# A turn of the row maxima one score pair later, in a Macaron block on one Trainium2 core

## The chip, the cores and the metric

The kernel runs on one core of one Trainium2 chip. The metric is device time in microseconds (us) of one execution; lower is better.

## The reference

Four batches of 512 tokens with 128 channels go through three residual parts: half a feed-forward network, attention, half the same network again.

```python
x = x + 0.5 * ffn(layernorm(x))
x = x + attn(layernorm(x))
x = x + 0.5 * ffn(layernorm(x))

def attn(x):                                  # 16 heads of 8 channels
    q, k, v = split(x @ w_attn + b_attn)      # by heads: (b, h, t, d)
    a = softmax(where(causal, q @ k.T / sqrt(8), -inf))
    return (a @ v).reshape(b, t, c) @ w_proj + b_proj
```

The network, `ffn`, has 512 hidden channels, a GELU, and weights to which products of 16 tokens of the batch itself are added. All arithmetic is float32.

## The kernel before

Every engine has its program, written out by hand; the order on an engine is the order in its program, and semaphores tie the engines together. The 16 heads of a batch are four quads of four heads. A quad of a batch is a group here: group t = 4*b + j for quad j of batch b, 16 groups in all.

A group goes through two rounds of scores. In the first, `S0` to `S9` (`scores`, L978), TensorE multiplies q by k into a bank of PSUM, query rows on the partitions; VectorE adds the causal mask and takes the (negative) maximum of each row (`maxima`, L1315, with a short read of the accumulator behind each). Ten chunks hold the 40 causal blocks of a quad: four chunks of 512 columns, four of 384 + 128, two of 256 + 256. When all ten are done, GpSimd splits the maxima into three bfloat16 terms (`split_max`, L594 to L600), and the turn `M` (`max_transposes`, L1020) transposes them on TensorE. ScalarE copies the result to SBUF (`max_rows`, L758, tile `nmaxT`), and two small DMAs of SP (`load_max`, L462) put it beside q as three more rows. In the second round, `E0` to `E9` (L1002), TensorE computes the scores again, now keys on the partitions and with the maxima added by the extra rows, and ScalarE takes the exponential of each chunk (`exps`, L749). GpSimd zeroes the masked triangles (L619), and the turns `V0` to `V4` (`pv`, L1036) multiply by v, with a column of ones for the denominators. Every second group ScalarE copies the result out (`y_out`, L787, "the y copy" below), `Y` (L1046) transposes it back to rows, ScalarE copies that (`yq_rows`, L797) and it is normalised. Once a batch, `YT` (L1053) transposes the normalised rows and `PROJ` (L1063) multiplies by the projection.

The groups are pipelined. In step t TensorE has the first scores of group t, each chunk beside the same chunk of the second scores of group t-2, `M` of group t-1, V of group t-3, and `Y`, `YT`, `PROJ` of older ones (`LATER`, L306). The order of the turns within a step stands in four strings (L298 to L301), one for each quad: `FIRST` for j = 0, `ODD` for 1 and 3, `THIRD` for 2. `YT` stands in FIRST and `PROJ` in THIRD, but they do something only from batch 2 on; steps 0 to 3 are batch 0, 4 to 7 batch 1, and steps 8 to 15 run in a loop over batches 2 and 3. In steps 1 and 2, turns of the first network and the q, k and v of the last two batches stand between the score chunks as well (L1138 to L1145). Step 16 and 17 finish the last two groups and lead into the second network.

The first scores, `M`, `Y`, `YT` and `PROJ` share a ring of four PSUM banks (`TURNS`, L313): a turn takes the bank of the turn four places ahead of it, and `ring_before` (L342) makes it wait until that one's reader is done. For a score chunk that is its maxima (semaphore `s_max`), for `M` ScalarE's copy (`mT_ok`), for `Y` and `YT` theirs (`yq_ok`, `yT_ok`). The second scores rotate through three other banks, so a chunk waits for the exponential three chunks ahead (`exp_done`).

ScalarE's order in a step is written in `attention` (L809): two exponentials, `yq_rows` in odd steps, two exponentials, the copy of the maxima, two exponentials, `proj_rows` or `proj_out`, four exponentials, the y copy in even steps. The exponentials of step 2 are written apart (L824 to L828). SP's queue issues, in each step, the loads of the next group's q and k (`load_quad`, L456) and then the DMAs of the maxima.

Of the kernel before, what the change touches and what calls it, by code (L numbers as in the profile page):

```python
# [37 lines left out]
def macaron_program(nc, x, w_attn, b_attn, w_proj, b_proj, W1, b1, W2, b2, scale, out):  # L38
# [6 lines left out]
    QUADS = NH // 4  # L45
# [12 lines left out]
    with ExitStack() as ctx:  # L58
# [172 lines left out]
        def need(eng, s, value):  # L231

            if isinstance(value, int) and value <= 0:
                return
            eng.wait_ge(s, value)
# [17 lines left out]
        def back(b, j, n):  # L253

            b2, j2 = (b, j - n) if j >= n else (b - 1, j - n + QUADS)
            if j2 < 0:
                b2, j2 = b2 - 1, j2 + QUADS
            if isinstance(b2, int) and (b2 < 0 or b2 >= B):
                return None
            return b2, j2  # L260
# [29 lines left out]
        def e_bank(j, c):  # L290

            return e_ps[:, (E_CHUNKS * j + c + j // 2) % 3, :]
# [2 lines left out]

        EVEN = "S0 S1 V0 S2 S3 V1 M S4 S5 V2 S6 S7 V3 S8 S9 V4"  # L298
        ODD = "S0 S1 V0 Y S2 S3 V1 M S4 S5 V2 S6 S7 V3 S8 S9 V4"
        FIRST = "S0 S1 V0 S2 S3 V1 M S4 S5 YT V2 S6 S7 V3 S8 S9 V4"  # L300
        THIRD = "S0 S1 V0 S2 S3 V1 M S4 S5 PROJ V2 S6 S7 V3 S8 S9 V4"  # L301
        STEPS = [order.split() for order in (FIRST, ODD, THIRD, ODD)]

        V_PARTS = ((0, 0, 256), (0, 256, 512), (1, 128, 512), (2, 256, 512), (3, 384, 512))
# [394 lines left out]
        def _(act):  # L699
# [28 lines left out]
            def qk(b, sides=(0, 1)):  # L728

                for n, src, split, sent, parts, full, bias, scaled in (  # L730
                        (0, q_ps[b], q_split, q_sent, qp, qf, bqs[:, 0:1], SCALE),
                        (1, k_ps[b], k_split, k_sent, kp, kf, b_cols[:, HB + 1:HB + 2], 1.0)):
                    if n not in sides:
                        continue
                    act.wait_ge(qk_done, 2 * b + n + 1)

                    need(act, split, 3 * (b - 1))
                    need(act, sent[b % 2], b // 2 * SENT)
                    act.activation(full[:, b % 2, :], src, ACT.Identity, bias=bias, scale=scaled).then_inc(qk_evac, 1)  # L739
                    act.activation(parts[:, b % 2, 0, :], src, ACT.Identity, bias=bias, scale=scaled  # L740
                                   ).then_inc(qk_evac, 1)

            def exps(b, j, chunks):
                t = 4 * b + j

                need(act, pv_done, t - 1)
                for c in chunks:
                    act.wait_ge(e_done, E_CHUNKS * t + c + 1)
                    act.activation(PT[:, j % 2, c * 512:(c + 1) * 512], e_bank(j, c), ACT.Exp  # L749
                                   ).then_inc(exp_done, 1)  # L750

            def max_rows(b, j):
                act.wait_ge(mT_done, 4 * b + j + 1)
                at = back(b, j, 2)
                if at:
                    act.wait_ge(m_in[at[1]], 32 * (at[0] + 1))
                bank = ring_bank(b, j, "M").bitcast(BF16)
                act.activation(nmaxT[:, j % 2, :], bank[0:12, 0:T], ACT.Copy).then_inc(mT_ok, 1)  # L758
# [49 lines left out]

            def attention(b, steps=range(QUADS)):  # L809
                for j in steps:  # L810
                    for n, step, args in ((2, exps, (range(0, 2),)), (QUADS, yq_rows, ()), (2, exps, (range(2, 4),)),
                                          (1, max_rows, ()), (2, exps, (range(4, 6),)), (QUADS + 1, proj_rows, ()),
                                          (QUADS + 3, proj_out, ()), (2, exps, (range(6, 10),)),
                                          (3, y_out, ())):
                        at = back(b, j, n)
                        if step is yq_rows:
                            if at and j % 2 == 1 and not (isinstance(b, int) and b == B):
                                step(*at)
                        elif step in (proj_rows, proj_out):
                            if at and j == (0 if step is proj_rows else 2):  # L820
                                step(at[0])
                        elif at and not (step is y_out and at[1] % 2 == 0):
                            step(*at, *args)
            exps(0, 0, range(0, 1))  # L824
            qk(B - 1, (1,))
            exps(0, 0, range(1, 4))
            max_rows(0, 1)
            exps(0, 0, range(4, 10))  # L828
            attention(0, [3])
            attention(1)  # L830
            with act.Fori(2, B) as b:
                attention(b)
# [596 lines left out]
```

## Time and profile before

| | us |
|---|---|
| median of 3 runs | 226.02 (225.61 to 228.81) |
| the profiled execution | 225.41 |
| its span, first to last instruction | 223.7 |

The profiled execution's own time is 1.7 us longer than its span: what lies around the first and the last instruction. Sums are made against 225.41, and the median of the runs is 0.61 above that. In the rows below, PE is TensorE, PEld its weight loads, DVE VectorE, ACT ScalarE, POOL GpSimd, and SPq the DMA issues of SP. A line of the program is given as L and its number. Busy shares are averages over the whole span; stalls are the idle time in square brackets, with the instruction that ended them.

### The profile page before, as it was taken

The numbers are of one execution on the slowest core, as the hardware profiler recorded it, in microseconds if no ns is written. First come the engines' busy times: TensorE is split into PE (matmuls) and PEld (weight loads), VectorE is DVE, ScalarE is ACT, GpSimd is POOL, SyncE is SP. The second block draws the span as 40 slices with busy tenths as digits, with TensorE's granted clock in tenths as the row PEclk, the third lists the DMA queues.
The fourth block names the chain that finished last, engine by engine and source line by source line (L and its number), as shares of the span: only waits on it lengthen the run. The fifth ranks groups of instructions, "written<-read, shape, count | busy, mean of one in ns | idle before, by whom it ended". The sixth has DMA issues, their size and how long they took to land.

```text
span 223.7 us, 5944 instructions
## 1 busy us (share of the span) xinstructions
PE 201.9 (90%) x1755; PEld 104.8 (47%) x1755; DVE 187.8 (84%) x770; ACT 146.3 (65%) x264; POOL 110.6 (49%) x217
## 2 busy tenths in 40 slices
PE   4899999999966989999989899899899899999993
PEld 1568757546413233424333344333333345489763
DVE  4599969879978999999999989999989957838511
ACT  2262562540578788879879789789789896931440
POOL 3445301182395686686537547645657768303000
PEclk9999999999999799999999999999999999999999
DMA  5623039645044223362202202210200050023311
GB/s 179 185 79 98 17 111 299 187 139 206 0 146 146 70 75 126 110 197 73 63 14 75 74 7 73 71 56 23 67 1 2 3 176 17 1 98 80 108 50 47
DMA packets 20899, 19.86 MB, mean 89 GB/s; under 512 B 2062, under 2 KB 19852, under 8 KB 20876
## 3 DMA queue, kind: packets, MB, share of 16 engines
q1 hardware_dynamic: 20048, 19.04, 27.2%
q10 hardware_dynamic: 828, 0.53, 0.8%
q8 instruction: 12, 0.20, 0.4%
q14 instruction: 11, 0.09, 0.1%
HBM read 12.00 MB, written 7.37 MB: 87 GB/s over the span
## 4 chain that ended last, share of the span: by engine, by line
PE 56%; DVE 18%; issue 10%; ACT 5%; POOL 4%; DMA 3%; DVEq 1%; ACTq 1%; POOLq 0%
PE PS L927 11%; PE PS L905 11%; PE PS L1036 9%; DVE PS L1315 8%; PE PS L978 7%; DVE nmax L1315 6%; PE PS L1002 4%; PE PS L893 3%; DMA scale_bc<-in_L_ffn_scale 3%; PE PS L1063 2%; PE PS L941 2%; PE PS L1020 2%; PE PS L958 1%; ACT qf L739 1%; PE PS L1053 1%
## 5 line engine op out<-in xcount | busy, mean ns | idle before, releaser
L1315 DVE CUSTOM_DVE_ANT_0 PS<-PS,causal 128x512 f32<-128x512 f32 (+3 forms) x256 | 116.1, 528 | 6.7 <-PE PS L978 6.5
L749 ACT ACTIVATE PT<-PS 128x512 f32<-128x512 f32 x160 | 86.3, 593 | 8.8 <-PE PS L1002 7.3
L619 POOL TENSOR_SCALAR_AFFINE_SELECT PT<-PT 128x512 f32<-128x512 f32 x64 | 39.6, 641 | 32.6 <-ACT PT L749 32.3
L978 PE MATMUL PS<-kb,qb 48*128 48x512 bf16 (+3 forms) x256 | 52.1, 303 | 4.0 <-DVE nmax L1315 2.0
L1036 PE MATMUL PS<-PT,v_st 128*32 128x256 f32 (+2 forms) x640 | 50.7, 393 | 2.9 <-ACT yT_raw L787 2.2
L1002 PE MATMUL PS<-qb,kb 51*128 51x128 bf16 (+3 forms) x256 | 51.4, 303 | 0.3 <-ACT PT L749 0.2
L978 PEld LDWEIGHTS PS<-kb,qb 48*128 48x128 bf16 x256 | 17.7, 94 | 40.2 <-DVE nmax L1315 21.1
L1315 DVE DVE_READ_ACCUMULATOR2_ANT nmax<- 128x1 f32 x256 | 36.4, 142 | 0.0
L927 PEld LDWEIGHTS PS<-w2e,hT 128*128 128x128 f32 x256 | 30.2, 192 | 2.2 <-issue 2.1
L927 PE MATMUL PS<-w2e,hT 128*128 128x128 f32 x256 | 31.2, 276 | 0.0
L532 POOL TENSOR_TENSOR rstd<-var_eps,mhalf 128x4 f32<-128x4 f32 x12 | 12.3, 1026 | 35.0 <-DVE var_eps L1196 31.9
L905 PE MATMUL PS<-xT,w1e 128*128 128x512 f32 x64 | 29.5, 599 | 0.0
L725 ACT ACTIVATE hT<-PS,b_cols 128x512 f32<-128x512 f32 x32 | 21.7, 688 | 11.0 <-PE PS L905 10.3
L1036 PEld LDWEIGHTS PS<-PT,v_st 128*32 128x32 f32 x640 | 13.1, 108 | 21.4 <-issue 15.9
L1002 PEld LDWEIGHTS PS<-qb,kb 51*128 51x128 bf16 x256 | 17.6, 94 | 7.6 <-ACT PT L749 3.0
L1206 DVE TENSOR_SCALAR xn<-x_sb,mv,rstd 128x128 f32<-128x128 f32 x48 | 14.4, 376 | 2.9 <-POOL rstd L532 2.7
L905 PEld LDWEIGHTS PS<-xT,w1e 128*128 128x128 f32 x64 | 11.4, 190 | 11.4 <-issue 10.7
L714 ACT ACTIVATE xT<-PS 128x512 f32<-128x512 f32 x8 | 4.8, 596 | 15.3 <-PE PS L893 15.3
L758 ACT ACTIVATE nmaxT<-PS 12x512 bf16<-12x512 bf16 x16 | 9.3, 583 | 5.4 <-PE PS L1020 5.2
L1257 DVE SCALAR_TENSOR_TENSOR x_sb<-PS,x_sb 128x512 f32<-128x512 f32 x8 | 5.5, 686 | 8.7 <-PE PS L927 8.7
L1189 DVE BATCH_NORM_STATS2 stats<-x_sb 128x6 f32<-128x128 f32 x48 | 10.4, 279 | 1.8 <-DMA x_sb<-in_L_attn_x 1.6
L1243 DVE SCALAR_TENSOR_TENSOR w2e<-even_bc,odd_s,w2T 128x128 f32<-128x128 f32 x28 | 10.5, 442 | 0.0
(106 smaller groups left out, 206.9 us busy)
## 6 DMA issues: line engine op xcount, KB each, us to landing
even_bc<-even_rows SPq DMA_DIRECT2D x7, 512.0 KB, 3.7
qb<-q_rows SPq DMA_DIRECT2D x32, 96.0 KB, 2.3
kb<-k_rows SPq DMA_DIRECT2D x32, 96.0 KB, 2.3
q_rows<-qp SPq DMA_DIRECT2D x4, 384.0 KB, 2.8
k_rows<-kp SPq DMA_DIRECT2D x4, 384.0 KB, 2.6
x_sb<-in_L_attn_x SPq DMA_DIRECT2D x4, 256.0 KB, 5.6
q_rows<-qp SPq DMA_DIRECT2D x4, 256.0 KB, 3.0
k_rows<-kp SPq DMA_DIRECT2D x4, 256.0 KB, 2.9
```

The source lines that it names most:

```text
L532: pool.tensor_tensor(rstd[:, n % 2, :], var_eps[:, n % 2, :], mhalf[:, :], ALU.pow).then_inc(ln_rstd, 1)
L619: pool.affine_select(out=part, in_=part, compare_op=ALU.is_ge, fill=0.0, base=0, pattern=[[0, 4], [1, P]], channel_multiplier=-1).then_inc ...
L725: act.activation(hT[:, g % 2, i, :], h_bank(g, i), ACT.Gelu, bias=b_cols[:, i:i + 1]).then_inc(gelu_done, 1)
L749: act.activation(PT[:, j % 2, c * 512:(c + 1) * 512], e_bank(j, c), ACT.Exp).then_inc(exp_done, 1)
L905: pe.matmul(h_bank(g, i), w1e[:, g % 2, i * P:(i + 1) * P], xT[:, g % 2, :]).then_inc(h_done, 1)
L927: last = pe.matmul(bank[:, t * P:(t + 1) * P], hT[:, g % 2, i, t * P:(t + 1) * P], w2e[:, g % 2, i * P:(i + 1) * P], start=(f == 1 and i = ...
L978: return pe.matmul(dst, rows_of(qb, hh, j, ROWS)[:, i * P:w], rows_of(kb, hh, j, ROWS)[:, 0:w])
L1002: return pe.matmul(e_bank(j2, c)[:, off:off + w], rows_of(kb, hh, j2, ROWS + 3)[:, kblk * P:(kblk + 1) * P], rows_of(qb, hh, j2, ROWS + 3) ...
L1036: last = pe.matmul(y_ps[32 * hh:32 * hh + 32, lo:hi], v_st[:, j % 2, kblk, hh, :], PT[:, j % 2, off + lo:off + hi], start=(n == 0 and j % ...
L1206: last = dve.tensor_scalar(xn[:, b, i, :], src[:, b * NT + i, :], mv[:, n % 2, i, 0:1], rstd[:, n % 2, i:i + 1], ALU.subtract, ALU.mult)
L1243: last = dve.scalar_tensor_tensor(out=rows(w2e[:, g % 2, :]), in0=e[:, i, :].rearrange("p (q r) -> p r q", r=4), scalar=odd_s[:, g % 2, 4 ...
L1315: return dve.tensor_tensor_reduce(out=src, in0=src, in1=causal[:, T - src.shape[1]:T], scale=-1.0, scalar=-NEG, op0=ALU.add, op1=ALU.min, ...
```

## The change

`M` stands one pair of score chunks later in every step: behind S5 instead of behind S3. ScalarE's copy follows it, behind the sixth exponential instead of the fourth, both in the general order and where the start is written apart. Nothing else is edited; the ring's waits follow from the order by `ring_before`.

```diff
-        ODD = "S0 S1 V0 Y S2 S3 V1 M S4 S5 V2 S6 S7 V3 S8 S9 V4"
-        FIRST = "S0 S1 V0 S2 S3 V1 M S4 S5 YT V2 S6 S7 V3 S8 S9 V4"
+        ODD = "S0 S1 V0 Y S2 S3 V1 S4 S5 M V2 S6 S7 V3 S8 S9 V4"
+        FIRST = "S0 S1 V0 S2 S3 V1 S4 S5 M YT V2 S6 S7 V3 S8 S9 V4"
...
-                    for n, step, args in ((2, exps, (range(0, 2),)), (QUADS, yq_rows, ()), (2, exps, (range(2, 4),)),
-                                          (1, max_rows, ()), (2, exps, (range(4, 6),)), (QUADS + 1, proj_rows, ()),
+                    for n, step, args in ((2, exps, (range(0, 2),)), (QUADS, yq_rows, ()), (2, exps, (range(2, 6),)),
+                                          (1, max_rows, ()), (QUADS + 1, proj_rows, ()),
...
-            exps(0, 0, range(1, 4))
+            exps(0, 0, range(1, 6))
             max_rows(0, 1)
-            exps(0, 0, range(4, 10))
+            exps(0, 0, range(6, 10))
```

`EVEN`, which no step uses, and `THIRD` change in the same way.

TensorE in step 1, from behind q of batch 2. L1020 is `M`, L949 k, L958 v, L893 the transposes of the last batch, L978 the first scores; a chunk of 384 + 128 columns is two rows. Before:

```order
L1020 MATMUL PS<-ident_b,nmax_p 12x128 [waits s_max,m_split]
L1020 MATMUL PS<-ident_b,nmax_p 12x128 x3
L978 MATMUL PS<-kb,qb 128x384 [waits s_max]
L978 MATMUL PS<-kb,qb 128x128
L949 MATMUL PS<-xT_qkv,wqk_by_dim 128x512 [waits gelu_done,qk_evac]
L978 MATMUL PS<-kb,qb 128x384 [waits s_max]
L978 MATMUL PS<-kb,qb 128x128
L958 MATMUL PS<-wattn,xT_qkv 128x128 x4
L978 MATMUL PS<-kb,qb 128x384 [waits s_max]
L978 MATMUL PS<-kb,qb 128x128
L978 MATMUL PS<-kb,qb 128x384 [waits mT_ok]
L978 MATMUL PS<-kb,qb 128x128
```

And now:

```order
L978 MATMUL PS<-kb,qb 128x384 [waits s_max]
L978 MATMUL PS<-kb,qb 128x128
L949 MATMUL PS<-xT_qkv,wqk_by_dim 128x512 [waits gelu_done,qk_evac]
L978 MATMUL PS<-kb,qb 128x384 [waits s_max]
L978 MATMUL PS<-kb,qb 128x128
L958 MATMUL PS<-wattn,xT_qkv 128x128 x4
L1020 MATMUL PS<-ident_b,nmax_p 12x128 [waits s_max,m_split]
L1020 MATMUL PS<-ident_b,nmax_p 12x128 x3
L978 MATMUL PS<-kb,qb 128x384 [waits s_max]
L978 MATMUL PS<-kb,qb 128x128
L978 MATMUL PS<-kb,qb 128x384 [waits s_max]
L978 MATMUL PS<-kb,qb 128x128
```

`M` moved behind v, and the last chunk shown, S7, no longer waits for the copy of the maxima (`mT_ok`) but for the maxima of S4.

TensorE in step 6 (quad 2 of batch 1, no `PROJ` yet), from V2 (L1036) to S7, each first score with its second score (L1002). Before:

```order
L1036 MATMUL PS<-PT,v_st 32x384 [waits p_masked]
L1036 MATMUL PS<-PT,v_st 32x384 x3
L978 MATMUL PS<-kb,qb 128x384 [waits mT_ok]
L1002 MATMUL PS<-qb,kb 128x384 [waits exp_done]
L978 MATMUL PS<-kb,qb 128x128
L1002 MATMUL PS<-qb,kb 128x128
L978 MATMUL PS<-kb,qb 128x384 [waits s_max]
```

And now, from `M`, which stands just ahead of V2:

```order
L1020 MATMUL PS<-ident_b,nmax_p 12x128 [waits s_max,m_split]
L1020 MATMUL PS<-ident_b,nmax_p 12x128 x3
L1036 MATMUL PS<-PT,v_st 32x384 [waits p_masked]
L1036 MATMUL PS<-PT,v_st 32x384 x3
L978 MATMUL PS<-kb,qb 128x384 [waits s_max]
L1002 MATMUL PS<-qb,kb 128x384 [waits exp_done]
L978 MATMUL PS<-kb,qb 128x128
L1002 MATMUL PS<-qb,kb 128x128
L978 MATMUL PS<-kb,qb 128x384 [waits s_max]
```

S6 waited for the copy of the maxima and now waits for S4's maxima; S7 waited for S4's maxima and now waits for S5's.

ScalarE in step 7, from `yq_rows` (L797) to the sixth exponential. Before:

```order
L797 ACTIVATE w_raw<-PS 128x288 [waits y_norm,yq_done]
L749 ACTIVATE PT<-PS 128x512 [waits e_done,pv_done]
L749 ACTIVATE PT<-PS 128x512 [waits e_done]
L758 ACTIVATE nmaxT<-PS 12x512 [waits m_in0,mT_done]
L749 ACTIVATE PT<-PS 128x512 [waits e_done,pv_done]
L749 ACTIVATE PT<-PS 128x512 [waits e_done]
```

And now, to the seventh:

```order
L797 ACTIVATE w_raw<-PS 128x288 [waits y_norm,yq_done]
L749 ACTIVATE PT<-PS 128x512 [waits e_done,pv_done]
L749 ACTIVATE PT<-PS 128x512 [waits e_done] x3
L758 ACTIVATE nmaxT<-PS 12x512 [waits m_in0,mT_done]
L749 ACTIVATE PT<-PS 128x512 [waits e_done,pv_done]
```

Four exponentials in a row stand ahead of the copy where two stood.

## Rows read from the trace of the kernel before

**Rows 1.** The page, part 1: busy time, share of the span, instructions of each engine.
```profile
PE 201.9 (90%) x1755; PEld 104.8 (47%) x1755; DVE 187.8 (84%) x770; ACT 146.3 (65%) x264; POOL 110.6 (49%) x217
```

**Rows 2.** Groups between 112 and 175 us: count, busy us, mean ns, idle before, releaser.
```profile
L1315 DVE CUSTOM_DVE_ANT_0 PS<-PS,causal 128x512 f32<-128x512 f32 (+3 forms) x128 | 58.0, 528 | 2.9 <-PE PS L978 2.9
...
L1315 DVE DVE_READ_ACCUMULATOR2_ANT nmax<- 128x1 f32 x128 | 18.2, 142 | 0.0
```

**Rows 3.** Timeline of step 1: start us, us, engine, line, operation [idle before <-releaser].
```profile
60.05 0.57 ACT L758 ACTIVATE nmaxT<-PS 12x512 bf16<-12x512 bf16 x1
...
60.67 0.11 PEld L978 LDWEIGHTS PS<-kb,qb 48*128 48x128 bf16 x2 [0.36 <-ACT nmaxT L758]
...
61.69 0.60 ACT L714 ACTIVATE xT_qkv<-PS 128x512 f32<-128x512 f32 x1 [1.07 <-PE PS L893]
```

**Rows 4.** Timeline of step 2, from v of the last batch to S4's maxima.
```profile
67.89 1.16 PE L958 MATMUL PS<-wattn,xT_qkv 128*128 128x128 f32 x8 [0.77 <-ACT kp L740]
...
68.98 0.39 PE L1020 MATMUL PS<-ident_b,nmax_p 128*12 128x128 bf16 x4
69.30 0.33 PE L978 MATMUL PS<-kb,qb 48*128 48x384 bf16 x1
...
69.73 0.57 DVE L1315 CUSTOM_DVE_ANT_0 PS<-PS,causal 128x384 f32<-128x384 f32 x1 [1.04 <-PE PS L978]
```

**Rows 5.** Timeline of step 5: V0, S2, exponentials, S2's maxima, M, copy, V2, DMAs.
```profile
88.84 0.64 PE L1036 MATMUL PS<-PT,v_st 128*32 128x256 f32 x8 [0.39 <-issue]
...
90.00 0.39 PE L978 MATMUL PS<-kb,qb 48*128 48x512 bf16 x1
...
90.51 1.09 ACT L749 ACTIVATE PT<-PS 128x512 f32<-128x512 f32 x2
...
90.69 0.73 DVE L1315 CUSTOM_DVE_ANT_0 PS<-PS,causal 128x512 f32<-128x512 f32 x1
...
91.27 0.39 PE L1020 MATMUL PS<-ident_b,nmax_p 128*12 128x128 bf16 x4
...
91.69 0.59 ACT L758 ACTIVATE nmaxT<-PS 12x512 bf16<-12x512 bf16 x1
...
92.13 0.85 PE L1036 MATMUL PS<-PT,v_st 128*32 128x384 f32 x8
...
92.30 1.50 SPq L462 DMA_DIRECT2D qb<-nmaxT  x2
```

**Rows 6.** Timeline of TensorE's weight loads: E0 of steps 6 and 8.
```profile
95.20 0.09 PEld L1002 LDWEIGHTS PS<-qb,kb 51*128 51x128 bf16 x1 [0.18 <-DMA qb<-nmaxT]
...
109.53 0.09 PEld L1002 LDWEIGHTS PS<-qb,kb 51*128 51x128 bf16 x1 [0.19 <-ACT PT L749]
```

**Rows 7.** Timeline of steps 6 and 7: S7, S6's maxima, y copy, V0, S2's maxima.
```profile
100.34 0.33 PE L978 MATMUL PS<-kb,qb 48*128 48x384 bf16 x1
...
100.90 0.60 DVE L1315 CUSTOM_DVE_ANT_0 PS<-PS,causal 128x384 f32<-128x384 f32 x1
...
102.66 0.60 ACT L787 ACTIVATE yT_raw<-PS 128x512 f32<-128x512 f32 x1
...
103.37 0.64 PE L1036 MATMUL PS<-PT,v_st 128*32 128x256 f32 x8 [0.34 <-issue]
...
105.26 0.73 DVE L1315 CUSTOM_DVE_ANT_0 PS<-PS,causal 128x512 f32<-128x512 f32 x1
```

**Rows 8.** Timeline of steps 8 and 9: M, YT, S6's maxima, and step 9's V0.
```profile
112.98 0.38 PE L1020 MATMUL PS<-ident_b,nmax_p 128*12 128x128 bf16 x4 [0.40 <-POOL nmax_p L600]
...
114.14 0.66 PE L1053 MATMUL PS<-ident,y_all 128*128 128x128 f32 x4 [0.18 <-DVE nmax L1315]
...
116.09 0.57 DVE L1315 CUSTOM_DVE_ANT_0 PS<-PS,causal 128x384 f32<-128x384 f32 x1 [0.48 <-PE PS L978]
...
118.80 0.64 PE L1036 MATMUL PS<-PT,v_st 128*32 128x256 f32 x8 [0.54 <-ACT yT_raw L787]
```

**Rows 9.** Timeline of step 16: M of the last group.
```profile
174.69 0.39 PE L1020 MATMUL PS<-ident_b,nmax_p 128*12 128x128 bf16 x4 [0.83 <-POOL nmax_p L600]
```

More of the change, by code:

```diff
@@ L292, in e_bank @@
             return e_ps[:, (E_CHUNKS * j + c + j // 2) % 3, :]
-        EVEN = "S0 S1 V0 S2 S3 V1 M S4 S5 V2 S6 S7 V3 S8 S9 V4"
-        ODD = "S0 S1 V0 Y S2 S3 V1 M S4 S5 V2 S6 S7 V3 S8 S9 V4"
-        FIRST = "S0 S1 V0 S2 S3 V1 M S4 S5 YT V2 S6 S7 V3 S8 S9 V4"
-        THIRD = "S0 S1 V0 S2 S3 V1 M S4 S5 PROJ V2 S6 S7 V3 S8 S9 V4"
+        EVEN = "S0 S1 V0 S2 S3 V1 S4 S5 M V2 S6 S7 V3 S8 S9 V4"
+        ODD = "S0 S1 V0 Y S2 S3 V1 S4 S5 M V2 S6 S7 V3 S8 S9 V4"
+        FIRST = "S0 S1 V0 S2 S3 V1 S4 S5 M YT V2 S6 S7 V3 S8 S9 V4"
+        THIRD = "S0 S1 V0 S2 S3 V1 S4 S5 M PROJ V2 S6 S7 V3 S8 S9 V4"
         STEPS = [order.split() for order in (FIRST, ODD, THIRD, ODD)]
```

## The prediction, made before the changed kernel ran

> **What bounds the kernel now.** I read the page first, then the costliest groups of the middle stretch, then the timeline step by step. On the page the reader is to see two engines near the top, TensorE at 90% and VectorE at 84% of the span [rows 1]. An average over unlike stages doesn't tell which of them sets the pace, so the second view is the groups between 112 and 175 us, where the loop over batches 2 and 3 runs: in those 63 us VectorE stood idle 2.9 us before its maxima (L1315), every time for scores from TensorE [rows 2]. VectorE sets the pace there, and a change elsewhere costs or gains only what reaches it. The 2.9 us are four stalls, one in each step with YT or PROJ: 0.48 us at 116.09, before S6's maxima [rows 8], is one of them.
>
> Below, step t is the one in which the scores S of group t stand, beside the exponents' scores E of group t-2; M in it belongs to group t-1. From M runs a chain: four transposes, ScalarE's copy, two small DMAs issued by SP, and E0 of step t+1. The reader is to see that it has no slack now: in step 5 the DMAs are issued at 92.30 [rows 5], and E0 of step 6 starts at 95.20 after a wait of 0.18 us that the DMA ends [rows 6]. So from issue to use are 2.90 us. E0 of step 8 waits too, but for an exponential.
>
> **The change part by part.** Instructions are neither added nor removed. Per step, M and the copy move behind S4, S5, E4, E5; each turn's bank of the ring goes to the fourth turn behind it, so other turns wait for other things.
>
> Copy later: in step 5 it starts at 91.69, right behind two exponentials of 1.09 us together [rows 5]. Now two more come first: 1.09 us later, and so the DMAs and E0 of the next step. What stands behind E0 on TensorE's queue is S1, V0 and the rest of that step, so everything hangs on how far TensorE was ahead of VectorE.
>
> Gain in step 1: S7 waited 0.36 us for the copy at 60.05, and behind S7 stand the transposes of the last batch, whose copy at 61.69 ScalarE had waited for [rows 3]. S7 now waits for S4's maxima, which are over by then, and S9 takes the copy's bank. M itself now follows v, so the copy comes a few tenths later, and nothing waits for it before S9. -0.36, between -0.36 and 0.
>
> Gain in step 2: VectorE idles 1.04 us until S4, and ahead of S4 on TensorE stand v (from 67.89) and M, from 68.98 to 69.30 [rows 4]. With M behind S5, S4 starts 0.32 us earlier. -0.32, between -0.39 and 0. Sum so far -0.68, for VectorE from step 2's S4 on.
>
> Loss in step 5: V0 (88.84) was released by ScalarE's y copy, behind step 4's tenth exponential, and the last four exponentials follow turns that don't move; so V0 stays where it is. Step 5's S2 comes 1.16 us behind it, at 90.00, and its maxima at 90.69 [rows 5]. From a score matmul's start to its maxima are at least 0.43 us for 384 columns [rows 4]; for 512 I take 0.55. The maxima can't begin before 90.55, so 0.14 of the 0.68 are left. +0.54, between 0 (V0 moves along) and 0.68.
>
> Loss in step 6: this step has neither YT nor PROJ (no batch is far enough), so its S6 now waits for S4's maxima instead of M's copy, S7 for S5's instead of S4's. S5's maxima end with a read of the accumulator, 0.14 us [rows 2], that runs beside the start of S6's at 100.90, that is at 101.04, or 100.9 with the 0.14 us gained; S7 had started at 100.34 [rows 7]. It, S8, S9, their exponentials and the y copy (102.66) come 0.6 us later, and V0 of step 7 at 103.97 instead of 103.37. S2 follows 1.16 us later as in step 5, its maxima 0.55 after that: 105.68, where they had begun at 105.26 [rows 7]. So VectorE is 0.42 us behind the old timeline: +0.56, between 0 and 1.1 (twice the value, for steps 3 and 4 that I cost at nothing, because VectorE's stock of scores there covers a late E0).
>
> Batches 2 and 3: step 7's copy is 0.6 + 1.09 us later, and E0 of step 8 comes at 111.2 instead of 109.53 [rows 6]. From E0 to M's end TensorE has two pairs of scores (at most 0.63: from S2 to M are 1.27 us in step 5, of which V1 is 0.64), V0 (0.64), S2 to V1 (1.27), and S4, S5 and M (0.86, from 91.27 to 92.13) [rows 5]: 3.4 us, to 114.6. YT started at 114.14 because it waits for S3's maxima (its bank, before and after) [rows 8]; these now end 0.42 later, 114.56. The two meet: YT loses nothing, and the old stall before S6 stays as it is. In steps 10, 12, 14 E0 is only 1.09 us late, so 0.6 us are spare. In steps 9, 11, 13, 15 V0 waits 0.54 us for the y copy [rows 8] anyway, which covers an E0 that comes somewhat late. 0, between 0 and the slow rival below. The two loads of the next group that SP issues behind these DMAs have a whole step to land; ScalarE's later copies (yT, p, y) each wait for turns that don't move.
>
> A rule that speaks against the change: "Issue the DMA early, do compute, wait on its semaphore late" (the Trainium skill, DMA: Bandwidth & Descriptors, Rules for kernel authors); here the issue moves back and the wait stays. In its section Anatomy of one DMA the same page puts the fixed cost at about 2.0 us on GpSimd's path. As an estimate, the second of the two issues (half of 1.50 us behind the first) plus 2.0 makes 2.75 instead of the 2.90 of the trace, and the sum would be some 0.15 us lower. The trace's number is used.
>
> Tail: M of step 16 waits 0.83 us for GpSimd's split [rows 9]. E4 and E5 now fill part of this, worth up to 0.33 us; but E0 of that step is again about 1.1 us late and uses it up. 0, between -0.33 and +0.3.
>
> **Sum.** -0.36 - 0.32 + 0.54 + 0.56 = +0.42 us. The profiled execution took 225.41 us (span 223.7), so 225.8; the median of the runs, 226.02, lies 0.61 above it: 226.4.
>
> **The rivals.**
> Slower, the chain becomes a loop that sets the pace: E0, M, copy, DMA, next E0. Worked out, it takes 3.4 us to M's end, some 0.5 to the copy, 1.09 for two exponentials, 2.9 for copy and DMA: 7.9 us if nothing overlaps. From V0 of step 7 to V0 of step 9 (103.37 to 118.80) two steps took 15.43 us, 7.7 each [rows 7, 8]. For it: the two are that close. Against it: 3.4 is made of upper ends, and the odd steps start from the y copy, not from E0. It decides where M ends later than S3's maxima in steps 8, 10, 12 and 14. Its price is the shift itself there, 4 x 1.09 = 4.4: 230.8.
> Faster, the start's gain survives: V0 of steps 5 and 7 moves along with VectorE, and the tail gives 0.33: 226.02 - 0.68 - 0.33 = 225.0. For it: VectorE shows no stall between the 1.04 us of step 2 and the 0.48 us of step 8 [rows 4, 8], so it would take all that it is given. Against it: step 6's banks.
> Faster, the stalls before S6 go: 226.4 - 2.9 = 223.5. M no longer stands between S3 and S4, but YT and PROJ wait for S3's maxima in both versions, so there is little for it.
>
> **How the numbers follow.** Forecast 0.50 (its own range 225.7 to 227.2); the start's gain survives 0.28; the loop 0.17, of which a little over half passes 2%; the stalls go 0.02; something not thought of, faster by more, 0.03. 2%, 4.5 us, is about what a measurement of this kernel can tell from no change. Faster 0.03, within 0.87, slower 0.10. The range goes from the surviving gain, a little below 225.0, to most of the way to the loop, 229.8.
>
> **What would show each step.** After the change the profile should show: no wait of S7 for the copy in step 1; VectorE's stall in step 2 at 0.7 instead of 1.04 us; waits of E0 for the DMA of nmaxT that grow from two to most steps, 0.5 to 1.1 us each; new short VectorE stalls in steps 5 and 7 before S2, about 0.5 us each; and the four stalls before S6 still 2.9 us together. I am wrong if VectorE's idle time between 112 and 175 us grows by more than 1 us (the loop), if it has no new stall in steps 3 to 7 (the gain survives), or if the stalls before S6 shrink.

## The result, and the profile after

| kernel | median us | lowest us | executions | against before |
|---|---|---|---|---|
| before, beside it | 226.56 | 225.61 | 4 | |
| changed | 228.50 | 228.37 | 4 | 1.0101 (1.0054 to 1.0149) |
| before, in the three later comparisons | 226.34, 226.32, 227.03 | 225.31, 225.15, 225.02 | 35 each | |
| changed, five more rounds | 228.36 | 226.94 | 12 | 1.0069 (1.0041 to 1.0096) |

The last column is the ratio of the times with its 95% interval. The changed kernel is slower by something under one per cent: within 2%, and inside the range of 225.0 to 229.8, but outside the forecast's own 225.7 to 227.2. The profiled execution took 228.46 us (span 226.7), 3.05 more than the one of before, where +0.42 was forecast.

The executions of most kernels here fall into groups some 1.5 to 2 us apart, and the slower group mostly has the lower mean granted clock (the share of TensorE's 2.4 GHz that the chip granted: 0.985 or less against 0.99 or 1.00), so a median mixes how often the clock falls with what the turns cost, and the lowest time is given beside it.

First the views shown before, in the order of their rows. The page's first part answers to [rows 1]; no engine works more or less than it did.

```profile
PE 202.0 (89%) x1755; PEld 104.3 (46%) x1755; DVE 188.2 (83%) x770; ACT 146.7 (65%) x264; POOL 111.0 (49%) x217
```

The groups of VectorE, in the window moved by 3 us (115 to 178), answer to [rows 2]:

```profile
L1315 DVE CUSTOM_DVE_ANT_0 PS<-PS,causal 128x512 f32<-128x512 f32 (+3 forms) x128 | 58.0, 534 | 2.9 <-PE PS L978 2.9
```

The stalls are 2.9 us as before, so the loop over batches 2 and 3 lost nothing; step 8's S6 starts 3.12 us later than in [rows 8], step 14's 3.15. All of the difference, but for 0.03 us, arose before 112 us.

The timeline of steps 0 to 7, as far as it answers to [rows 3], [rows 4], [rows 5] and [rows 7] (start, duration, engine, line, operation, the idle time before it with its releaser):

```profile
51.86 0.39 PE L978 MATMUL PS<-kb,qb 48*128 48x384 bf16 x2
52.43 0.11 PEld L978 LDWEIGHTS PS<-kb,qb 48*128 48x128 bf16 x2 [0.47 <-DVE nmax L1315]
...
54.27 0.43 DVE L1315 CUSTOM_DVE_ANT_0 PS<-PS,causal 128x256 f32<-128x256 f32 x1 [0.35 <-PE PS L978]
...
62.60 0.59 ACT L758 ACTIVATE nmaxT<-PS 12x512 bf16<-12x512 bf16 x1 [0.46 <-PE PS L1020]
63.51 0.60 ACT L714 ACTIVATE xT_qkv<-PS 128x512 f32<-128x512 f32 x1 [0.33 <-PE PS L893]
...
71.90 0.57 DVE L1315 CUSTOM_DVE_ANT_0 PS<-PS,causal 128x384 f32<-128x384 f32 x1 [0.48 <-PE PS L978]
...
91.54 0.64 PE L1036 MATMUL PS<-PT,v_st 128*32 128x256 f32 x8 [0.54 <-issue]
...
93.27 0.70 DVE L1315 CUSTOM_DVE_ANT_0 PS<-PS,causal 128x512 f32<-128x512 f32 x1 [0.36 <-PE PS L978]
...
104.58 0.57 DVE L1315 CUSTOM_DVE_ANT_0 PS<-PS,causal 128x384 f32<-128x384 f32 x1 [0.22 <-issue]
...
108.41 0.70 DVE L1315 CUSTOM_DVE_ANT_0 PS<-PS,causal 128x512 f32<-128x512 f32 x1
```

The gains are there: the last batch's copy waits 0.33 instead of 1.07 us, S4 of step 2 0.48 instead of 1.04. New are waits of VectorE before S2 of step 5 (93.27, +2.58 against [rows 5]), S7 of step 6 (104.58) and S2 of step 7 (108.41, +3.15 against [rows 7], some 0.2 us that the view prints no bracket for). And new is one that the prediction doesn't have at all: in step 0 S7, which now has the bank of S5, takes its weights 0.47 us late (52.43, behind S6 at 51.86) because it waits for S5's maxima, and VectorE then misses S8 (54.27).

The waits of TensorE from 70 to 180 us, grouped (total us, times, longest), now and, of its weight loads, before:

```profile
PE PS L1002 <- DMA qb<-nmaxT: 5.4, 8, 0.9
...
PEld PS L1002 <- DMA qb<-nmaxT: 0.7, 2, 0.5
```

E0's matmuls now wait for the DMA of the maxima, as forecast from [rows 6], where before only two weight loads did; `M`'s wait for GpSimd [rows 8, 9] is gone.

The largest piece lies before any moved instruction. The stretches of the start and of step 2 (start:end, length, busy us of PE, PEld, DVE, ACT, POOL, granted clock, DMA share, GB/s):

```profile
8.00:10.00 2.00, 1.14 (x4) 0.63 (x5) 1.69 (x11) 0.18 (x1) 0.55 (x2) 0.81 0.35 103
10.00:12.00 2.00, 2.00 (x11) 1.94 (x10) 0.10 (x1) 0.60 (x1) 1.58 (x4) 0.50 0.08 24
12.00:14.00 2.00, 2.00 (x17) 2.00 (x17) 1.37 (x6) 0.00 (x0) 1.25 (x4) 0.84 0.00 0
...
68.00:70.00 2.00, 2.00 (x7) 0.29 (x6) 0.64 (x3) 1.68 (x4) 1.30 (x6) 0.50 0.62 219
```

In the profile of before:

```profile
10.00:12.00 2.00, 2.00 (x21) 2.00 (x20) 1.05 (x4) 0.60 (x1) 1.86 (x4) 1.00 0.05 15
...
72.00:74.00 2.00, 2.00 (x14) 0.55 (x14) 2.00 (x11) 1.08 (x2) 1.61 (x3) 0.63 0.14 37
74.00:76.00 2.00, 2.00 (x16) 0.41 (x12) 2.00 (x9) 1.09 (x2) 1.45 (x6) 0.52 0.54 162
```

TensorE's wait for the small loads of the start, changed and before:

```profile
8.62 0.22 PE L867 MATMUL PS<-ident,b_rows 4*128 4x4 f32 x1 [1.34 <-DMA scale_bc<-in_L_ffn_scale]
...
8.48 0.22 PE L867 MATMUL PS<-ident,b_rows 4*128 4x4 f32 x1 [0.63 <-DMA scale_bc<-in_L_ffn_scale]
```

At 10 to 12 us the granted clock is 0.50, the level of 1.2 GHz; in the profile of before it is 1.00 there. TensorE had just stood idle 1.34 us for the small loads, where it had stood 0.63 before; the four transposes ahead of them took 0.66 us instead of 1.01. The first scores of step 0 are 1.73 us late from here. A second fall, at 68 to 70, catches the k projection in step 2; in the profile of before it came at 72 to 76, while VectorE had scores in stock. So the profile pair adds two accidents of the clock to the change, or the change brings them about. That had to be told apart first.

### The profile page after: what moved, and what is told of

The parts are those of the page before. It is cut to its first block, busy times and chain, and to the rows that moved or that the text cites. A ratio compares the mean times of both kernels' runs of the same rounds, so it can differ in the third digit from the quotient of the medians.

```text
span 226.7 us, 5938 instructions
## 1 busy us (share of the span) xinstructions
PE 202.0 (89%) x1755; PEld 104.3 (46%) x1755; DVE 188.2 (83%) x770; ACT 146.7 (65%) x264; POOL 111.0 (49%) x217
## 4 chain that ended last, share of the span: by engine, by line
PE 59%; DVE 14%; issue 9%; DMA 7%; ACT 6%; SPq 2%; ACTq 1%; DVEq 0%; POOL 0%
PE PS L1036 11%; PE PS L905 11%; PE PS L927 11%; PE PS L978 7%; DVE PS L1315 6%; PE PS L1002 4%; DMA qb<-nmaxT 4%; DVE nmax L1315 4%; PE PS L893 3%; DMA scale_bc<-in_L_ffn_scale 3%; PE PS L1063 2%; PE PS L941 2%; PE PS L1046 2%; SPq L462 2%; PE PS L958 2%
## 5 line engine op out<-in xcount | busy, mean ns | idle before, releaser
L978 PE MATMUL PS<-kb,qb 48*128 48x384 bf16 (+3 forms) x256 | 52.3, 303 | 4.4 <-DVE nmax L1315 3.1
L1036 PE MATMUL PS<-PT,v_st 128*32 128x256 f32 (+2 forms) x640 | 50.9, 390 | 3.2 <-ACT yT_raw L787 2.1
L1002 PE MATMUL PS<-qb,kb 51*128 51x128 bf16 (+3 forms) x256 | 48.7, 303 | 5.4 <-DMA qb<-nmaxT 5.4
L1315 DVE DVE_READ_ACCUMULATOR2_ANT nmax<- 128x1 f32 x256 | 37.9, 148 | 0.0
L978 PEld LDWEIGHTS PS<-kb,qb 48*128 48x128 bf16 x256 | 17.2, 94 | 42.5 <-DVE nmax L1315 27.6
L1036 PEld LDWEIGHTS PS<-PT,v_st 128*32 128x32 f32 x640 | 13.5, 108 | 21.9 <-issue 16.2
L1002 PEld LDWEIGHTS PS<-qb,kb 51*128 51x128 bf16 x256 | 16.8, 94 | 13.5 <-ACT PT L749 5.9
L1233 DVE SCALAR_TENSOR_TENSOR w1e<-even_bc,odd_s,w1T 128x128 f32<-128x128 f32 x28 | 10.0, 420 | 1.8 <-DMA even_bc<-even_rows 1.4
```

The lines of the kernel that those rows point to most:

```text
L978: return pe.matmul(dst, rows_of(qb, hh, j, ROWS)[:, i * P:w], rows_of(kb, hh, j, ROWS)[:, 0:w])
L1002: return pe.matmul(e_bank(j2, c)[:, off:off + w], rows_of(kb, hh, j2, ROWS + 3)[:, kblk * P:(kblk + 1) * P], rows_of(qb, hh, j2, ROWS + 3) ...
L1036: last = pe.matmul(y_ps[32 * hh:32 * hh + 32, lo:hi], v_st[:, j % 2, kblk, hh, :], PT[:, j % 2, off + lo:off + hi], start=(n == 0 and j % ...
L1315: return dve.tensor_tensor_reduce(out=src, in0=src, in1=causal[:, T - src.shape[1]:T], scale=-1.0, scalar=-NEG, op0=ALU.add, op1=ALU.min, ...
```

## The experiments

Twelve runs follow. In their expectations "theory A" is that the change itself costs little and the rest of the 3 us is the clock; the letters of the rivals are explained in each.

**The changed kernel again.** Nothing edited.

> The changed kernel unaltered, in five more rounds. Theory A (the turns cost about 0.4 us, the other 2.6 us of the first profile are two places of the start where the granted clock fell earlier than in the profile of before, by chance): about 0.4 to 1.5 us above the kernel before in the median, with single times from 225.5 up, and where the granted clock stays 1.00 until 20 us the maxima of step 0's S3 stand near 47.6 us again. Rival B (the change itself costs one per cent): 2 to 3 us above, in nearly every round, and every row from step 2 on 2 us or more behind.

Measured: 228.36 us median, 226.94 lowest, 1.0069 (1.0041 to 1.0096). One time of twelve is 1.6 us above the lowest of before, the others 2.5 and more. That is rival B's picture. But the profiled execution shows the clock at 0.50 again at 10 to 12 us and step 0's first maxima 1.83 us late, and a second fall between 74 and 82 us. It doesn't separate the two.

**The clock held, in both kernels.** Eight matmuls into free banks, read by nobody.

```diff
+            warm_start(4)
             def bias_transposes():
...
-                               (1, "S7"): lambda: transposes(1, B - 1), (1, "S9"): lambda: q(B - 1)})
+                               (1, "S7"): lambda: transposes(1, B - 1), (1, "S9"): lambda: (q(B - 1), warm(4, False, 4))})
```

Before with them:

> The kernel before with eight matmuls more that nobody reads: four behind the W1 transposes (0.22 us each at full clock, in the idle time that waits for the small loads) and four behind the last q projection (in the 1.36 us that wait for its eviction). Both theories: granted clock 1.00 at 8 to 14 us, the time within 0.5 us of before where the clock of before did not fall there either, and smaller where it did.

Changed with them:

> The changed kernel with the same eight matmuls. Theory A: with the clock held in both, it stands 0 to 0.8 us above the kernel before with the same matmuls, and at step 0's S3 (maxima near 47.6 us) level with it. Rival B: 1.5 to 3 us above it.

Measured: before 225.86 us median, 225.20 lowest (against before without them 0.9981, 0.9949 to 1.0014); changed 227.51 and 226.94 (1.0046, 1.0017 to 1.0076). So +1.65 in the medians and +1.74 in the lowest times, these two at a mean granted clock of 1.00. Theory A's limit of 0.8 is passed, rival B's range is met: about 1.7 us go with the change, and only the rest with the clock. The two profiles, both at full clock in the start, show where. The table takes the start of each of VectorE's 256 maxima in the one from the same in the other; the last line is the last residual (220.35 and 221.86).

| up to | changed behind before, us | of this, here |
|---|---|---|
| step 0, S0 | 0.13 | 0.13 (start) |
| step 0, S9 | 0.60 | +0.47 |
| step 2, S0 | 0.24 | -0.36 |
| step 2, S4 | -0.08 | -0.32 |
| step 5, S0 | -0.18 | -0.10 |
| step 5, S3 | 0.28 | +0.46 |
| step 6, S9 | 0.61 | +0.33 |
| step 7, S3 | 0.85 | +0.24 |
| step 15, S0 | 0.88 | +0.03 |
| last residual | 1.51 | +0.63 |

The forecast's four terms, -0.36, -0.32, +0.54 and +0.56, stand in it as -0.36, -0.32, +0.46 and +0.57 (0.33 in step 6 and 0.24 in step 7). What was costed at nothing and isn't: step 0 and the end. The rows that explain most are in step 4. TensorE, then ScalarE, then TensorE and VectorE of the changed kernel with the eight matmuls (lines are one higher there than in the kernel shown):

```profile
85.74 0.33 PE L979 MATMUL PS<-kb,qb 48*128 48x384 bf16 x1 [0.30 <-DVE nmax L1316]
86.50 0.33 PE L979 MATMUL PS<-kb,qb 48*128 48x384 bf16 x1 [0.37 <-DVE nmax L1316]
...
87.85 1.08 ACT L749 ACTIVATE PT<-PS 128x512 f32<-128x512 f32 x2 [0.30 <-PE PS L1003]
88.83 0.60 ACT L787 ACTIVATE yT_raw<-PS 128x512 f32<-128x512 f32 x1
...
89.53 0.64 PE L1037 MATMUL PS<-PT,v_st 128*32 128x256 f32 x8 [0.52 <-issue]
...
91.26 0.70 DVE L1316 CUSTOM_DVE_ANT_0 PS<-PS,causal 128x512 f32<-128x512 f32 x1 [0.35 <-PE PS L979]
```

And from the kernel before with the eight matmuls, `M` of step 4 and V0 of step 5:

```profile
84.20 0.39 PE L1021 MATMUL PS<-ident_b,nmax_p 128*12 128x128 bf16 x4 [0.79 <-POOL nmax_p L600]
...
89.09 0.64 PE L1037 MATMUL PS<-PT,v_st 128*32 128x256 f32 x8 [0.38 <-issue]
```

To be read downwards: in an even step S6 now has the bank of S4 and S7 that of S5, because `M` has gone behind them. Where `YT` and `PROJ` do nothing yet, both come while VectorE is just making those maxima, and wait for them (0.30 and 0.37); from step 8 on the list of TensorE's waits has none of a score for maxima. The second scores E6 to E9 stand in the same chunks, so the last exponentials are late, the y copy behind them, V0 of step 5, and S2: 0.35 us of VectorE. Step 6 does it again for step 7, having cost VectorE 0.33 us ahead of its own S7, and step 0 does it to its own S8.

The row of -0.10 hides two more terms. At S8 of step 4 VectorE loses 0.17 us by the same waits. At S4 of step 4 it gains 0.25: before, `M` stood ahead of S4 and waited 0.79 us for GpSimd's split, and VectorE stood for about as much as the gain. That gap may come from the clock, which in this profile of before fell at 72 to 76 us (0.59 and 0.56): the three runs below that leave `M` of step 4 where it was and show no fall there don't have it, though their value projection stands elsewhere. If so, the change at full clock costs 1.51 + 0.25 = 1.76 us by this estimate, near the 1.74 of the lowest times.

**The even steps alone.** Turn and copy moved where j is 0 or 2.

```diff
-        FIRST = "S0 S1 V0 S2 S3 V1 M S4 S5 YT V2 S6 S7 V3 S8 S9 V4"
-        THIRD = "S0 S1 V0 S2 S3 V1 M S4 S5 PROJ V2 S6 S7 V3 S8 S9 V4"
+        FIRST = "S0 S1 V0 S2 S3 V1 S4 S5 M YT V2 S6 S7 V3 S8 S9 V4"
+        THIRD = "S0 S1 V0 S2 S3 V1 S4 S5 M PROJ V2 S6 S7 V3 S8 S9 V4"
```

> The turn and the copy are moved in steps 0, 2 and the even steps after them alone; steps 1, 3, 5, 7 keep them where they were. Theory A (what costs in steps 5 and 7 is the later copy of the even step ahead, by its DMA and the E0 that waits for it): step 0 loses about 0.5 us (no group there whose turn could fill the bank), step 1 keeps its wait of S7 (0.36 us), step 2 gains about 0.5, and the waits of VectorE before S2 of steps 5 and 7 stay at 0.5 or more; together 0.5 to 1.2 us above before at an equal clock. Rival C (steps 5 and 7 lose by the place of the turn in the odd steps themselves): no new wait before S2 of steps 5 and 7, and the time within 0.3 us of before.

Measured: 227.16 us median, 226.41 lowest, 1.0022 (0.9992 to 1.0052). The lowest time is 1.10 us above the lowest of before. Step 0's wait (0.35 us), those of steps 5, 6 and 7 are all there, step 1's gain is not: theory A's places and its range, against rival C. Whether turn or copy makes the waits isn't told.

**All but FIRST** (with the eight matmuls). `FIRST` and its copy as before, `ODD` and `THIRD` moved.

> With the eight matmuls of the start, turn and copy moved in steps 1, 2, 3, 5, 6, 7 and so on, but left where they were in steps 0, 4, 8, 12, 16 (the order FIRST). Theory A (the loss has places: step 0's bank 0.50 us, step 5 behind step 4's late copy 0.46, the end 0.75 because step 16's late copy holds SyncE's queue, all three due to FIRST; steps 6 and 7 0.6 due to THIRD; gains of 0.36 and 0.32 in steps 1 and 2): no new wait of VectorE before S8 of step 0 nor before S2 of step 5, even_rows on SyncE's queue 0.9 us earlier again, and 225.6 to 226.3 us, 1.2 to 1.9 under the changed kernel with the eight matmuls (227.5). Rival B (each moved turn costs its part): three quarters or more of the loss stay, 227.0 or more.

Measured: 225.04 us lowest, 227.07 median, 1.0007 (0.9969 to 1.0044). At the granted clock of 1.00 five executions lie between 225.04 and 225.26, level with the 225.20 of before and 1.7 to 1.9 below the changed kernel; the other seven, at 0.985, lie at 227.0 to 227.8, which is why the median looks like rival B's. In its profile step 0's and step 5's waits are gone and step 6's 0.22 us is left. And `even_rows` is no longer behind the rest: 1.74 us later than in before with the eight matmuls, where VectorE is 1.75. The lowest times lie below theory A's range of 225.6 to 226.3 and the others above it; on balance `FIRST` alone accounts for the loss.

**The odd steps alone** (with the eight matmuls).

> With the eight matmuls, turn and copy moved in the odd steps alone. Theory A: the odd steps only gain, the 0.36 us that S7 of step 1 waited; no new wait in steps 0, 2 to 7: 225.3 to 225.7 us against 225.9 for the kernel before with the eight matmuls. Rival C (the later copy of an odd step delays the E0 behind it as that of an even step does): new waits of 0.3 us or more before S2 or S6 in steps 4, 6 or 8 and 226.2 us or more.

Measured: 224.80 us lowest, four of the twelve up to 225.22; eight between 226.6 and 227.3 at 0.981 to 0.985; 226.70 median, 0.9987 (0.9953 to 1.0022). Step 2's S0 comes 0.48 us earlier than in the profile of before, and steps 0 and 4 to 7 have no wait that isn't the clock's. By the lowest time the gain over before is 0.4 us, as theory A has it, though below its range of 225.3 to 225.7; the median lies above it, for in most executions the clock was lower, and in the profile it fell in step 3. The stretches of this run:

```profile
70.00:72.00 2.00, 0.89 (x12) 0.42 (x12) 2.00 (x10) 1.46 (x4) 1.17 (x2) 1.00 0.02 6
72.00:74.00 2.00, 2.00 (x15) 0.51 (x14) 2.00 (x13) 1.84 (x4) 1.61 (x4) 0.67 0.25 80
74.00:76.00 2.00, 1.98 (x16) 0.41 (x12) 2.00 (x9) 1.02 (x3) 1.39 (x6) 0.50 0.38 117
76.00:78.00 2.00, 2.00 (x22) 0.67 (x18) 1.70 (x7) 1.04 (x3) 1.45 (x2) 0.50 0.00 0
```

TensorE was busy 0.89 of 2 us at 70 to 72; behind that the clock fell and VectorE waited in step 3 (0.30 and 0.92 us) and step 4 (0.33). In the profile of before it fell at 72 to 76 us too, and VectorE stood some 0.23 us, in step 4. The eight matmuls hold the start, not this place.

**The last value projection later** (odd steps and the eight matmuls as well). VectorE waited 1.04 us in step 2 for S4, and the projection's eight matmuls (1.16 us) stand ahead of it [rows 4].

```diff
-            attention(0, [2], {(2, "S0"): lambda: k(B - 1), (2, "S3"): lambda: v(B - 1),
+            attention(0, [2], {(2, "S0"): lambda: k(B - 1), (2, "S5"): lambda: v(B - 1),
...
-                if c == 5:
+                if c == 7:
                     v_rows(B - 1)
```

> As the run with the odd steps alone, and the last value projection with its eight matmuls, 1.16 us, moved from ahead of S4 of step 2 to behind S5, VectorE's eviction of it from ahead of S5 to ahead of S7. Theory A (the 1.04 us that VectorE waits before S4 of step 2 are the time of that projection): the wait falls to 0.0 to 0.4, the time to 224.5 to 225.0 us. Rival D (the banks of step 2 come round too late anyhow, the wait goes over to S6 or to V0 of step 3, which needs the evicted values): within 0.2 us of the run with the odd steps alone.

Measured: 224.39 us median (224.22 to 225.69), 0.9914 (0.9888 to 0.9941): the best kernel here, below both by the median. Theory A's wait is met and its time passed by 0.1 us; rival D is right in that some of the wait goes over to S6. In step 2 VectorE waits 0.31 us before S6, in place of 1.04 before S4:

```profile
68.51 0.57 DVE L1316 CUSTOM_DVE_ANT_0 PS<-PS,causal 128x384 f32<-128x384 f32 x1
...
70.45 0.57 DVE L1316 CUSTOM_DVE_ANT_0 PS<-PS,causal 128x384 f32<-128x384 f32 x1 [0.31 <-PE PS L979]
...
87.83 0.64 PE L1037 MATMUL PS<-PT,v_st 128*32 128x256 f32 x8 [0.38 <-issue]
```

Eleven of twelve executions kept the clock at 0.998 or 1.00 in the mean, where the odd steps alone lost it in eight. And the last row is V0 of step 5, 1.26 us earlier than the 89.09 it has in before with the eight matmuls: V0 moves along when VectorE is early, and step 5 shows no wait.

**The end's DMA queue.** On SyncE the first `even_rows` of the second network stands behind the last load of the maxima.

```diff
             load_max(B - 1, 2)
+            sp.wait_ge(ln_head, ln(2, 0) + 1)
+            sp.dma_start(even_rows[0], xn[1:16:2, 0, 0, :]).then_inc(even_out, 16)
             load_max(B - 1, 3)
```

(`spread_even` then leaves that one out.)

> The changed kernel with the eight matmuls, and on SyncE's queue the first even_rows of the second feed-forward half issued ahead of the last load of nmaxT in place of behind it. Theory A (the end lost 0.75 us there because the late copy of step 16 holds the queue and the even_bc behind it): w1e's wait for even_bc falls from 2.34 us to under 0.8, the time from 227.5 to 226.5 to 227.0. Rival E (the landing of 4.9 us after the issue was chance, or the last load of nmaxT, now later by 0.7 us, delays the last exponentials by as much): 227.3 to 228.2.

Measured: 227.05 us median, 226.03 lowest, against 227.51 and 226.94. The issues and the wait, changed with the eight matmuls:

```profile
179.09 0.68 SPq L426 DMA_DIRECT2D even_rows<-xn  x1
180.86 0.37 SPq L432 DMA_DIRECT2D even_bc<-even_rows  x1
...
185.94 1.26 DVE L1234 SCALAR_TENSOR_TENSOR w1e<-even_bc,odd_s,w1T 128x128 f32<-128x128 f32 x3 [2.34 <-DMA even_bc<-even_rows]
```

and with the two issues exchanged:

```profile
177.52 0.68 SPq L499 DMA_DIRECT2D even_rows<-xn  x1
178.24 1.48 SPq L463 DMA_DIRECT2D qb<-nmaxT  x2
179.83 0.37 SPq L433 DMA_DIRECT2D even_bc<-even_rows  x1
...
183.64 1.51 DVE L1237 SCALAR_TENSOR_TENSOR w1e<-even_bc,odd_s,w1T 128x128 f32<-128x128 f32 x4
```

w1e's wait of 2.34 us is gone, and 0.5 (median) to 0.9 us (lowest) come back. Theory A by the wait; by the median it is 0.05 us above its range. What remains unexplained is the size: in the first run even_bc was in use 5.1 us after its issue (180.86 to 185.94), in the other profiles with the turn moved in step 16 it was 3.5 to 3.9, w1e waited up to 1.14 us, and the end lost nothing. So part of the 0.63 us is the late landing, which rival E called chance.

**The turn alone and the copy alone** (both with the eight matmuls). One half of the change each.

> With the eight matmuls: the turn moved in every step as in the change, ScalarE's copy left between the fourth and the fifth exponential, where it now waits for the turn. Theory A (step 0's 0.50 us is the turn's, by the banks; steps 5 to 7 and the end are the copy's, by its DMA): the new wait before S8 of step 0 is there, the copy ends less late than in the change, so the waits in steps 5 and 7 and the later even_rows at the end shrink, to 225.4 to 226.4 us at full clock; ScalarE pays with a wait ahead of the copy in each step, and if that is 0.5 us or more and reaches the loop's exponentials the time goes above 228. Rival F (the turn's place alone makes all the loss): 226.7 to 227.2 us at full clock, as the change.

Measured: 226.53 us median, 225.95 lowest: 0.75 above before by the lowest time. The waits of TensorE from 82 to 178 us, and VectorE in step 5:

```profile
PE PS L979 <- DVE nmax L1316: 1.3, 4, 0.4
...
PE PS L1003 <- DMA qb<-nmaxT: 0.4, 2, 0.3
```

```profile
92.55 0.70 DVE L1316 CUSTOM_DVE_ANT_0 PS<-PS,causal 128x512 f32<-128x512 f32 x1 [0.35 <-PE PS L979]
```

E0's waits for the DMA are down to 0.4 us (4.4 in the changed kernel over the same stretch), and step 5's 0.35 and step 6's 0.22 us of VectorE are as they were. So it isn't the copy nor its DMA that costs there. Theory A had that wrong, though its range of 225.4 to 226.4 holds; the place of the turn makes it, by the banks. At the end w1e waits 0.24 us: the end's loss is the copy's.

> With the eight matmuls: the turn where it was, ScalarE's copy behind the sixth exponential. Theory A: no new wait in step 0; the copy is as late as in the change, so steps 5 to 7 and the end lose as there, 0.5, 0.6 and 0.7 us; and S7, which takes the turn's bank, waits longer for the copy, in step 1 0.36 us and more, in others if the copy ends later than S6's maxima: 226.5 us or more at full clock. Rival F (the turn's place makes all the loss): 225.0 to 225.6 us at full clock, as before.

Measured: 228.94 us median, 226.91 lowest, 1.0097 (1.0059 to 1.0134). No wait before S2 of step 5, though the copy is late; against the expectation's steps 5 to 7. Instead, with the turn's bank still handed to S6 of the even steps, S6 waits for the copy:

```profile
88.35 0.09 PEld L979 LDWEIGHTS PS<-kb,qb 48*128 48x128 bf16 x1 [1.35 <-ACT nmaxT L758]
...
88.93 0.57 DVE L1316 CUSTOM_DVE_ANT_0 PS<-PS,causal 128x384 f32<-128x384 f32 x1 [0.42 <-PE PS L979]
```

and once more in step 6 (0.41 us). Rival F, the turn's place alone, is out by this run, theory A's waits by the one before: each half has its own cost. They don't add up, 0.75 and 1.71 us by the lowest times against 1.74 for both, which fits the banks: the moved turn takes the copy's bank away from S6.

**The projection alone, and the best kernel without the eight matmuls.**

> The kernel before with the eight matmuls and the last value projection behind S5, nothing of the change. If the odd steps' turns add their 0.36 us to this as they did alone: 224.6 to 225.0 us at full clock against 224.39 with both. If the projection alone makes all of it: 224.2 to 224.5.

Measured: 224.67 us median, 224.49 lowest, 0.9929 (0.9897 to 0.9961). The odd steps' turns add 0.28 us to the gain (224.39 with both), about as first expected.

> The odd steps' turns and the later projection without the eight matmuls. If the matmuls hold the clock in the start and in step 2: 224.3 us in the best runs, and several of 12 at 225.5 to 227. If the projection's place alone keeps TensorE busy enough in step 2 that the clock stays: 224.0 to 224.6 in nearly all.

Measured: 224.93 us median, 224.21 lowest, 0.9924 (0.9891 to 0.9958); five of twelve at 0.989 to 0.991, around 224.9, and two above 226.7. That is the first expectation, the best at 224.3 and four at 225.5 to 227. The projection's place gives most of the gain without help; the matmuls steady it, 0.5 us in the median.

## Why the prediction was right or wrong

**VectorE as the bound.** Right. The four stalls before S6 are 2.9 us in both, the loop kept its period, and every loss in the table's steps and at the end came in where VectorE had to wait.

**Gains in steps 1 and 2.** Right in place and size: -0.36 and -0.32 at full clock.

**Loss in step 5: the size right (0.46 for 0.54) by luck, the reason wrong.** The step that failed is "the last four exponentials follow turns that don't move; so V0 stays where it is". They follow S6 and S7, whose banks do move. V0 came 0.44 us later (89.53 against 89.09), and with VectorE 1.26 us early it came 1.26 us early. Nor was VectorE 0.68 us ahead there, as the sum has it, but 0.18. The rule on banks that the prediction itself worked out for step 6, S6 behind S4's maxima and S7 behind S5's, holds in steps 0, 2 and 4 too, and cost in steps 0 and 4; it was applied to one.

**Loss in step 6 and 7.** Right in the banks and in the sum, 0.57 for 0.56, but not in the way: the prediction lets V0 of step 7 carry all of it, where 0.33 falls ahead of step 6's own S7 and only 0.24 at step 7's S2. That the sum agrees so closely is luck as well.

**Step 0, missed.** The prediction's part on the start begins at step 1, since step 0 has no `M`. But its turn's place in the ring is there, empty, and it moves: S7's bank comes from S5 instead of S4, and S7 waits for maxima just being made. +0.47.

**The end, missed.** The prediction followed step 16's `M` to E0 and not past it on SyncE's queue, where `even_rows` stands behind the late load: costed at 0, between -0.33 and +0.3, measured +0.63 in the pair with the eight matmuls, and about nothing in the two profiles of the changed kernel without them, in which the transfer landed sooner and w1e waited 1.04 and 1.14 us.

**The chain to E0.** Right that the waits come (5.4 us of the matmuls, where two weight loads had waited 0.7), and right that they don't reach VectorE in the loop; that they hold V0 of steps 5 and 7 was theory A's thought, and the run with the turn alone has V0's delay almost without them. The rule that spoke against the change, to issue a DMA early and wait late (the Trainium skill, DMA: Bandwidth & Descriptors, Rules for kernel authors), was borne out at one place only: at the end, where another transfer stood behind it. There `even_rows` is issued 1.63 us later than in before with the same eight matmuls (177.46), 0.75 more than VectorE is behind; in the loop E0's waits, 3.7 of the 5.4 us, cost VectorE nothing.

**The sum.** +0.42 forecast; +1.51 in the pair of profiles with the eight matmuls, and about +1.7 by their times. +0.47 and +0.63 are the two terms left out, 0.13 lies in the start, and step 4's -0.25 and +0.17 nearly cancel. The other 0.3 us of the difference in the medians, and 1.3 of that between the two profiles, are left for the clock. Whether its fall in the start comes from the change isn't shown: both profiles of the changed kernel have it, the one of before doesn't, and the instructions there are the same. The run of the even steps, with half of the change and no matmuls added, kept 1.00 there. It stays open.

**The rivals.** The loop didn't close. "The start's gain survives" was right about V0, which moves along, and failed on the banks that it named against itself, step 6's, and on those of steps 0 and 4. The stalls before S6 didn't move.

## What to carry to other kernels

When a turn moves in a ring of buffers, write out for every stage, the first and the empty places too, whose buffer each turn now gets, and ask whether that reader is the engine that sets the pace: here a bank handed on from two score chunks ahead tied TensorE to VectorE, and one from three ahead cost nothing. Follow a late DMA down its queue to the next transfer and not only to its own reader. And before two profiles are compared by their sums, line them up instruction by instruction, since a fall of the clock in unchanged code can be larger than the change.

## What the runs showed of the hardware

Where the clock falls matters as much as that it falls. In the profile of before it fell at 72 to 76 us and cost VectorE at most some 0.25 us; in the run of the odd steps, in the same place, VectorE lost 1.7 us (from 0.48 ahead to 1.21 behind); the start's fall cost 1.73 and 1.83 us. Ahead of these falls TensorE had been idle or half idle: 1.34 us in the start, 0.89 busy of 2 us in step 2. The like didn't always bring one: behind 1.10 us of idle in the start of the even steps' run, and behind 0.79 us busy at 70 to 72 in the changed kernel with the eight matmuls, the clock stayed at 1.00.

The granted clock doesn't tell all. In the last run some of TensorE's matmuls at 9 to 11 us took as long as in the changed kernel at 0.50 (1.04 and 1.06 us there too), and the stretch shows a granted clock of 1.00:

```profile
9.19 1.04 PE L857 MATMUL PS<-ident_b 128*128 128x512 bf16 x2
10.01 1.06 PE L893 MATMUL PS<-ident,xn 128*128 128x128 f32 x4
```

```profile
10.00:12.00 2.00, 2.00 (x11) 1.99 (x10) 0.15 (x1) 0.60 (x1) 1.40 (x4) 1.00 0.13 37
```

In the run with the odd steps and the later projection the same two rows take 0.60 us each. Step 0's first maxima were 1.49 us behind the profile of before, and that execution took 225.69 us where the lowest of the kernel took 224.21.

That banks should rotate so that one is emptied while the next is filled stands in the Trainium skill (Perfetto Trace Analysis, Optimizing Tensor Performance). This case agrees and adds how far: both orders rotate through the same four banks, and only the distance differs, worth 0.30 and 0.37 us in step 4.
